# Pairwise interactions and a small tower on eight cores: two spacer buffers, an even order of the row sums, another choice of looked-up fields

**Trace summary.** The page is one execution under the profiler, slowest core; times in us unless marked ns, Lnnn a source line. Parts: engine busy times, 40 slices in busy tenths (PEclk is TensorE's granted clock), DMA queues, the critical chain, the costliest instruction groups (busy, mean ns, idle before and its releaser), DMA issues.

```text
span 226.4 us, 4168 instructions; the slowest of 8 cores (224.1 to 226.4 us)
## 1 busy us (share of the span) xinstructions
PE 203.2 (90%) x1470; PEld 125.5 (55%) x1470; DVE 132.8 (59%) x139; ACT 45.0 (20%) x119; POOL 95.7 (42%) x130
## 2 busy tenths in 40 slices
PE   7799991996089999999999999999999999999996
PEld 5476460544063647547473755737474756638683
DVE  1894974329024867909596695929677795914000
ACT  3336280303030330313030303210030300000022
POOL 2777575757666666666575757520000000000000
PEclk9699999599758999999999999999999999999999
DMA  5999543014953241513343241503000000000000
GB/s 104 277 294 334 199 109 110 13 30 141 284 208 110 74 143 20 191 20 104 110 107 110 83 133 35 185 9 116 3 0 3 0 0 0 4 0 3 0 0 0
DMA packets 9102, 20.75 MB, mean 92 GB/s; under 512 B 2301, under 2 KB 2574, under 8 KB 9082
## 3 DMA queue, kind: packets, MB, share of 16 engines
q1 hardware_dynamic: 6570, 18.19, 24.3%
q0 software_dynamic: 2048, 2.10, 5.4%
q10 hardware_dynamic: 464, 0.19, 0.7%
HBM read 20.48 MB, written 0.00 MB: 90 GB/s over the span
## 4 chain that ended last, share of the span: by engine, by line
PE 61%; POOL 15%; issue 11%; DVE 6%; DMA 4%; DVEq 0%; ACT 0%; POOLq 0%; ACTq 0%
PE T L435 31%; PE z L462 20%; POOL stage L290 10%; DVE prod L377 6%; POOL spacer L296 5%; DMA stage<-tbl,idx 3%; PE turn L473 2%; PE T L473 2%; PE T L452 2%; PE turn L415 1%; PE T L512 1%; DMA idx<-ids 1%; PE T L518 0%; PE turn L476 0%; PE T L476 0%
## 5 line engine op out<-in xcount | busy, mean ns | idle before, releaser
L377 DVE TENSOR_TENSOR prod<-T,p 128x1024 f32<-128x1024 f32 x95 | 110.6, 1218 | 64.6 <-PE T L435 59.1
L435 PE MATMUL T<-pT,w 64*128 64x256 f32 x780 | 107.5, 405 | 3.1 <-DVE prod L377 2.7
L435 PEld LDWEIGHTS T<-pT,w 64*128 64x128 f32 x780 | 77.2, 193 | 31.1 <-issue 26.2
L290 POOL DMA_INDIRECT stage<-tbl,idx x64 | 62.7, 979 | 50.8 <-POOL spacer L296 46.9
L462 PE MATMUL z<-prod,consts_sb 128*32 128x512 f32 x380 | 49.7, 604 | 0.0
L296 POOL TENSOR_TENSOR spacer<-spacer 128x200 f32<-128x200 f32 x61 | 32.6, 534 | 1.3
L462 PEld LDWEIGHTS z<-prod,consts_sb 128*32 128x32 f32 x380 | 14.4, 111 | 29.1 <-issue 29.1
L319 ACT COPY pT<-turn 128x256 f32<-128x256 f32 x17 | 6.3, 372 | 119.2 <-PE turn L415 107.4
L325 ACT COPY p<-turn 32x256 f32<-32x256 f32 x68 | 24.7, 363 | 0.8
L415 PE MATMUL turn<-consts_sb,stage 128*128 128x128 f32 x28 | 6.6, 319 | 13.9 <-DMA stage<-tbl,idx 13.9
L360 DVE TENSOR_SCALAR onehot<-looked_ids_sb,row_of_sb 128x512 f32<-128x512 f32 x32 | 16.1, 575 | 3.0 <-ACT looked_ids_sb L311 3.0
(11 more groups left out here) (37 smaller groups left out, 47.1 us busy)
## 6 DMA issues: line engine op xcount, KB each, us to landing
w<-param SPq DMA_DIRECT2D x25, 512.0 KB, 3.6
looked_tables<-tbl SPq DMA_DIRECT2D x8, 224.0 KB
w_sb<-w SPq DMA_DIRECT2D x7, 256.0 KB, 6.9
stage<-tbl,idx POOLq DMA_INDIRECT x64, 2.9
w<-param SPq DMA_DIRECT2D x2, 256.0 KB, 6.1
w_sb<-w SPq DMA_DIRECT2D x1, 512.0 KB, 8.3
looked_tables<-tbl SPq DMA_DIRECT2D x8, 26.0 KB
w<-param SPq DMA_DIRECT2D x1, 128.0 KB, 3.1
```

Of the source, the lines that this page charges most:

```text
L290: pool.indirect_dma_start(out=stage[:, n % STAGES, c, x, :], out_offset=None, in_=tables[f][:, :], in_offset=bass.IndirectOffsetOnAxis(ap= ...
L377: dve.tensor_tensor(to, sums, ps, ALU.mult).then_inc(prod_ready, 1)
L435: mm = pe.matmul(T[:, ring(n) + WIDE * t + B * h:ring(n) + WIDE * t + B * (h + 1)], w[rows, n % W_ITEMS, P * h:P * (h + 1)], values, start ...
```

**Timings so far.**

| what | value |
|---|---|
| median of 3 runs | 228.04 us |
| the profiled execution: time | 227.98 us |
| the profiled execution: span of its slowest core | 226.4 us |
| PE busy | 203.2 us (90% of the span), 1470 records |
| DVE busy | 132.8 us (59%) |
| POOL busy | 95.7 us (42%) |
| ACT busy | 45.0 us (20%) |
| matmuls of the items (L435), quads and singles | 107.5 us |
| matmuls of the row sums (L462) | 49.7 us |
| gathers (L290), 64 | 62.7 us |
| spacers (L296), 61 | 32.6 us |

**Reference program.**

```
e = stack([tbl_f[ids[:, f]] for f in range(40)], axis=1)      # 2048 x 40 x 64
z[b, pair] = sum over i, f of p[b, i] * param[f, pair, i] * q[b, f]
h = concatenate([z, dense_ctx], axis=1)                        # 780 + 16
h = maximum(h @ W_top1 + b_top1, 0)                            # 512
h = maximum(h @ W_top2 + b_top2, 0)                            # 256
y = h @ W_top3                                                 # 1
```

**Change tried.** Four things are edited.

- The spacer has two buffers, used in turn, and the wait for the spacer just made is gone. In its place, from the third spacer on, a wait ahead of a spacer asks for the one two before it, which has used the same buffer.
- The looked-up couples are 1, 2, 4 and 6 in place of 0, 1, 2 and 4. Couple 0 is the first to be gathered, then 3, 5, 7, 8 and so on; the four fields that move are reordered with it.
- Couple 1 is turned before couple 0 (TURN_ORDER), and couples 2 and 3 are turned right before the item that first needs them (1 and 2). Couple 2 waits for the copies of the first two couples.
- The row sums: each burst deals its items to the four parts so that they are loaded evenly, as far as the slots of the group allow, and the matmuls of a burst are issued in turn over the parts (`plan_order`), not two by two on one part. The number of matmuls stays. In matmuls per part, burst by burst for bursts 0 to 12, this gives before: 4,4,4,2; 4,4,4,4; 4,4,3,4; 4,4,4,6; 4,3,4,4; 4,5,4,2; 4,4,4,4; 3,4,4,6; 4,4,4,4; 4,3,4,4; 4,4,4,4; 4,5,4,4; 8,6,6,0. After the change bursts 4 and 9 are 4,4,4,3, burst 5 is 4,4,4,3, burst 7 is 4,4,4,5, burst 11 is 4,4,4,5, and the others are as before.

```diff
-LOOKED_COUPLES = [0, 1, 2, 4]
+LOOKED_COUPLES = [1, 2, 4, 6]
@@
-EARLY_COUPLES, EARLY_LEAD, TURN_LEAD = 6, 1, 3
+EARLY_COUPLES, FIRST_COUPLES, EARLY_LEAD, TURN_LEAD = 6, 4, 1, 3
+TURN_ORDER = [1, 0] + list(range(2, COUPLES))
@@ plan_sums, for every burst but the last
+        load = [0] * 4
+        for n in sorted(range(a, b), key=lambda n: ITEMS[n].kind):
+            single = ITEMS[n].kind == "single"
+            if single and half_free:
+                places[n], half_free = (half_free[0], half_free[1] + 2), None
+            else:
+                v = min((v for v in range(4) if used[v] < SLOTS), key=lambda v: (load[v], used[v], v))
+                places[n] = (v, ROWS_PER_SLOT * used[v])
+                used[v] += 1
+                if single:
+                    half_free = places[n]
+            load[places[n][0]] += 1 if single else 2
@@
+def plan_order(x):
+    parts = [[] for _ in range(4)]
+    for n in range(*BURSTS[x]):
+        if ITEMS[n].kind == "last":
+            for t, (v, row) in enumerate(PLACES[n]):
+                parts[v] += [(n, v, h, t, row) for h in range(2)]
+        else:
+            v, row = PLACES[n]
+            parts[v] += [(n, v, h, None, row) for h in range(1 if ITEMS[n].kind == "single" else 2)]
+    return [part[i] for i in range(max(map(len, parts))) for part in parts if i < len(part)]
@@
-        for F in range(COUPLES):
-            lead = EARLY_LEAD if F < EARLY_COUPLES else TURN_LEAD
+        for F in TURN_ORDER:
+            lead = 0 if F < FIRST_COUPLES else EARLY_LEAD if F < EARLY_COUPLES else TURN_LEAD
@@ gpsimd
                         if done > SPACED_FROM:
-                            pool.tensor_tensor(spacer[:, :], spacer[:, :], spacer[:, :], ALU.add).then_inc(spacer_ready, 1)
-                            pool.wait_ge(spacer_ready, 1 + done - SPACED_FROM)
+                            made = done - SPACED_FROM
+                            if made > 2:
+                                pool.wait_ge(spacer_ready, made - 1)
+                            space = spacer[:, made % 2, :]
+                            pool.tensor_tensor(space, space, space, ALU.add).then_inc(spacer_ready, 1)
@@ turn_couple
-                    pe.wait_ge(p4_ready, F if F > EARLY_COUPLES else F - 1)
+                    pe.wait_ge(p4_ready, F if F > EARLY_COUPLES else max(F - 1, 2))
@@ reduce
+                for i, (n, v, h, t, row) in enumerate(plan_order(x)):
+                    last = b == GROUP_ENDS[g] and all(u != v for _, u, *_ in plan_order(x)[i + 1:])
+                    values = prod[:, n % PROD_RING, h, :, :]
+                    ...
+                        mm = pe.matmul(z[32 * v:32 * v + 32, :], sel_single(row) if ITEMS[n].kind == "single" else sel_quad(row),
+                                       values.rearrange("p t b -> p (t b)"), start=v not in begun, stop=last)
```

More of the change, by code:

```diff
@@ L65, with plan_groups @@
 NI = len(ITEMS)
[L68 to L75, removed]
-            continue
[L77 to L84, removed]
+def plan_groups():
+    ends, taken, half_free = [], 0, False
+    for n, item in enumerate(ITEMS):
+        if len(ends) == FULL_GROUPS:
+            break
+        if item.kind == "single" and half_free:
+            half_free = False
+            continue
+        if taken == GROUP_ITEMS:
+            ends, taken, half_free = ends + [n], 0, False
+        half_free = half_free or item.kind == "single"
         taken += 1
-    return places
-PLACES = plan_sums()
+    return ends + [NI]
 FULL_GROUPS = 3
 W1_BLOCKS = 2 * FULL_GROUPS + 1
-FIRST_LAST = min(n for n in range(NI) if PLACES[n][0] == FULL_GROUPS)
+GROUP_ENDS = plan_groups()
+FIRST_LAST = GROUP_ENDS[FULL_GROUPS - 1]
 FIRST_ITEM = [min(n for n in range(NI) if max(f // 2 for f in ITEMS[n].fields) >= F) for F in range(COUPLES)]
 CHUNKS = [(0, 2), (2, 4)] + [(a, min(a + 4, NI)) for a in range(4, NI, 4)]
-GROUP_ENDS = [max(n for n in range(NI) if PLACES[n][0] == g) + 1 for g in range(FULL_GROUPS)] + [NI]
 def plan_bursts():
@@ L108, with group_of, plan_sums @@
 BURSTS = plan_bursts()
+def group_of(n):
+    return sum(n >= end for end in GROUP_ENDS)
+def plan_sums():
+    places, used, half_free = {}, [0] * 4, None
+    for a, b in BURSTS:
+        if a in GROUP_ENDS:
+            used, half_free = [0] * 4, None
+        if a >= FIRST_LAST:
+            for n in range(a, b):
+                m = 2 * (n - FIRST_LAST)
+                places[n] = [(x % LAST_QUADRANTS, ROWS_PER_SLOT * (x // LAST_QUADRANTS)) for x in (m, m + 1)]
+            continue
+        load = [0] * 4
[10 more added lines that the diff above has]
+            load[places[n][0]] += 1 if single else 2
+    return places
+PLACES = plan_sums()
 def burst_of(n):
     return next(x for x, (a, b) in enumerate(BURSTS) if a <= n < b)
+def plan_order(x):
[8 more added lines that the diff above has]
+    return [part[i] for i in range(max(map(len, parts))) for part in parts if i < len(part)]
 def build(B, CTX, table_rows, H1, H2):
@@ L443, in reduce @@
                     pe.wait_ge(p4_ready, EARLY_COUPLES)
-                for n in range(a, b):
-                    g, *place = PLACES[n]
-                    values = prod[:, n % PROD_RING, :, :, :]
-                    if g == FULL_GROUPS:
[L448 to L464, removed]
@@ new lines, in reduce @@
+                g = group_of(a)
+                if g and a == GROUP_ENDS[g - 1] and g < FULL_GROUPS:
+                    pe.wait_ge(z_taken, g)
+                begun = {v for y in range(x) if group_of(BURSTS[y][0]) == g for _, v, *_ in plan_order(y)}
+                for i, (n, v, h, t, row) in enumerate(plan_order(x)):
+                    last = b == GROUP_ENDS[g] and all(u != v for _, u, *_ in plan_order(x)[i + 1:])
+                    values = prod[:, n % PROD_RING, h, :, :]
+                    if g == FULL_GROUPS:
+                        mm = pe.matmul(z_last[32 * v:32 * v + 32, :], sel_quad(row), values[:, t, :],
+                                       start=v not in begun, stop=last, skip_group_check=True)
+                    else:
+                        mm = pe.matmul(z[32 * v:32 * v + 32, :], sel_single(row) if ITEMS[n].kind == "single" else sel_quad(row),
+                                       values.rearrange("p t b -> p (t b)"), start=v not in begun, stop=last)
+                    begun.add(v)
```

12 lines of the change are left out of this document (6 added, 6 removed).

**Effect.** New time over old: 0.949, so faster.

The changed kernel takes 216.73 us where the kernel before takes 228.02: a ratio of 0.949 (0.947 to 0.952), or 11.3 us less. Forecast were 215.2 us and a likely range of 212 to 218. Now and then an execution of any of these kernels takes much longer at a lower granted clock (one of these four took 244.0 us); the ratios leave such executions out, the medians do not. The profiled execution took 216.63 us, its cores spans of 211.7 to 215.1 us; the slowest is core 1.

The account below looks back on a forecast made before the run. Gathers held by POOL's spacer waits bound the first 63 us, matmuls the rest. 227.98 less 12.4 (quicker gathers) plus 1.3 (clock) less 1.7 (row sums) gives 215.2 us; likeliest case 212 to 218, 8 in 10 from 211.5 to 220.

Parts of the forecast that it names:

- What bounds the kernel: First 63 us: gathers on POOL, held by waits for its own spacers, bound the kernel; behind that, matmuls on TensorE.
- The gathers' pace: On POOL: without the wait behind each spacer, gathers start every 1.83 us in place of 2.28.
- my bounds: Gather period on POOL: 1.50 us if the issue hides behind the spacer, 2.28 if the wait was not the cause.
- The front, up to item 1: TensorE waits 2.8 us for couple 0's gather; item 0 at 17.1, couple 2's lookup at 18.5, item 1 at 22.6.
- The clock: Little TensorE work from 13.2 to 18.5 us may slow couple 2's lookup: cost 0 to 2.4 us, taken as 1.3.
- The rival that had the clock fall at full price: Clock falls at full price at couple 2's lookup and again around couple 6's: 218 to 220 us; chance 0.12.
- The lookups: Couple 4's lookup takes 3.55 us; couple 6's has 4.2 us of onehots and costs TensorE 4.5, ending at 37.8.
- The middle: Items 6 to 20: waits before couples 7 and 9 and half clock go; item 20 at 60.4, not 72.83, gaining 12.4 us.
- The row sums: Bursts 5 and 7 have a less full fullest part and shorten by 0.87 and 0.84 us, 1.7 together.
- POOL's old pace: Rival: gathers stay 2.28 us apart, so only the row sums gain: 226.3 us; chance 0.07.
- The clock fell once, not twice: Forecast had one possible fall, before couple 2's lookup; the rival added one around couple 6's, 218 to 220 us, chance 0.12.
- The sums kept their overlap: Rival: row-sum matmuls switching parts each time lose overlapped weight loads, costing 12.5 to 42 us: 228 to 257; chance 0.05.

Follow-up runs that it names:

- old_spacers: The changed kernel with the one-buffer spacer and its wait put back: 226.09 us, ratio 0.990 to the kernel before.
- spacers_only: The kernel before with only the two spacer buffers added, couples and row sums as before: 213.17 us, ratio 0.931.
- spacer_300: The changed kernel with spacers of 128x300 in place of 128x200: 219.00 us, ratio 0.961 to the kernel before.
- no_spacers: The changed kernel with the old looked-up couples 0, 1, 2, 4 and no spacer between gathers: 256.41 us.

**Why the prediction was right or wrong.**

**What bounds the kernel:** right. old_spacers and spacers_only show from both sides that POOL's wait for its own spacer set the first 63 us, and the gain of 9.5 us ahead of item 20 came the way that the forecast said.

**The gathers' pace:** 1.66 us and not 1.83. The idle time behind a spacer is 0.16 us, not the 0.31 of two bare gathers, so the issue of the next gather hides behind the spacer in part; it lay between my bounds. No later gather hung on it, as spacer_300 with its slower pace waits for none either.

**The front, up to item 1:** the times came as forecast on core 1, item 0 at 16.95 (17.1), couple 2's lookup at 18.44 (18.5), but by luck. Couple 0's gather was there a microsecond earlier than I had it: the wait was 1.81 us, not 2.8. Item 0 gained nothing by that, since ScalarE had begun couple 1's copies 1.4 us late (14.53) and copied couple 0 behind them, at 16.44. The forecast had no term for that; TensorE waits 1.58 us for it.

**The clock:** this term failed in size. I took 1.3 us of 0 to 2.4, on the reckoning that couple 3's landing would hide 1.1 us. The lookup took 6.67 us, 3.2 more than forecast (5.4 on the mean of the eight cores), and nothing hid it: couple 3's transposes, at 26.79, waited for no landing. Item 2 was 2.7 us later than in the sum without the clock, 1.4 later than with it. The rival that had the clock fall at full price was right in this step. Adding matmuls brought the lookup back to 3.67 us, so its cause is shown.

**The lookups:** this term failed too. I went by the row, 4.2 us of onehots, and set the rule of the Trainium skill (SBUF — State Buffer, "Who interferes with whom") beside it, by which closer spacers would add 0.3 us to a lookup. In the changed kernel the matmuls of couples 4 and 6 take 4.65 and 4.80 us where 3.55 and 4.5 stood in the forecast. I had given VectorE a head start for couple 4, because item 2 would wait for couple 3. It didn't wait, so the lookup followed the onehots at once; the clock has no part in this, as core 4, which kept its clock, took 4.74 us. Couple 6 cost TensorE 5.3 us (36.7 to 42.0), 0.7 more than the forecast's 33.2 to 37.8. The rule's sign bears out, as long onehots grow with the spacer and vanish without it, and so does its size here: the eight onehots of couple 6 took 4.62 us, those of couple 4 before 4.31. I should have added the 0.3.

**The middle:** burst 0 started at 46.84 where the sum had 42.9 + 1.3; the two terms above make that 2.6 us. From there to item 20 it took 16.5 us (63.37 - 46.84) and not 17.5, as items 17 to 19 took 2.9 us and not 3.4 and bursts 3.6 and not 3.7. So item 20 came 1.6 us later than the 61.7 of the sum, and that less the 0.1 that the row sums gave more is, to 0.1 us, the miss of 1.4 us in the profiled execution. The sum came this close because its misses partly cancel: 2.6 us too little up to burst 0, 1.0 too much behind it. W_top1 was issued at 55.60 and not near 52, as item 15 came later too. The two waits and both stretches at half clock are gone, and couple 10's gather wasn't waited for.

**The row sums:** 1.8 us measured from item 20 on, 1.7 forecast. The order of issue gains next to nothing, as forecast: 0.06 us in burst 6 (3.66 to 3.60).

**The rivals.** POOL's old pace gives 226.09 us where I had 226.3, but isn't what the change does. The clock fell once, not twice: from 25.1 to 200 us it is 1.00 on all eight cores. The sums kept their overlap.

**What the prediction did not ask:** whether each part of the change is a gain. It saw that item 0's earlier start buys nothing and that item 2 comes 2.7 us late even without the clock, and set this against a wait of 5.28 us before couple 7 that the quicker gathers remove anyway. With the two effects priced apart, the sum would probably have shown a better kernel than the one it was about.

**What to carry to other kernels.**

When one edit removes the wait that another edit was made to live with, price each alone: here the quicker spacers are worth 6.9%, the new couples cost 3.5%, and together they look like one gain. An early start of the first item is worth nothing if the second and third are what come late; follow the chain to the first point where all engines are busy. A filler instruction between DMA issues may do something no dependence shows: change its length step by step and look at every core.

**What the runs showed of the hardware that I had not expected.**

- With indirect gathers 1.2 to 1.5 us apart, cores 0 to 3 finished some 10 to 50 us late and cores 4 to 7 did not, in 18 of 18 executions. In the traces of the late cores the signals of an engine reach the next one microseconds late, from TensorE to VectorE 2.4 to 8.2 us and more in no_spacers. With gathers 1.66 us apart the same kernel took 209.7 us, and the signal behind the first lookup was 0.7 to 3.7 us late on some cores; with 2.28 us it was late on none of 24.
- A GpSimd addition of 128x200 fp32 takes 0.53 us, of 128x300 0.69, of 128x100 0.36 and of 128x40 0.26.
- In the changed kernel the granted clock fell on seven of eight cores after a stretch like that of core 1, in which TensorE worked 1.17 of 5.3 us.
